# One cross-attention kernel written out as a single chain of 36 iterations, with a new order of its steps

## Chip, cores and metric

The kernel runs on one core of a Trainium2 chip. The metric is the device time of one execution in microseconds (us). Before the change three runs took 3789.72, 3795.87 and 3796.15 us; the median is 3795.87.

## What is computed

Inputs are `x` (32 sequences of 100 rows of 128 numbers) and `ctx_1024` (32 contexts of 1444 rows of 128), all float32. Each sequence passes four layers, and its result has the shape of `x`:

```
layer 0: x += attention(rms_norm(x)) over itself, 16 heads of 64, with rotary positions, causal inside segments
         of 64, plus 16 learned and 16 pooled-context keys;   x += silu(g) * a @ ff_w2   (gated FFN)
layer 1: q, k, v = x @ Wq.T, ctx @ Wk.T, ctx @ Wv.T;  16 heads of 8, softmax over 1444 keys
         x = layernorm(x + out @ Wo.T) * gamma + beta
layer 2: x += attention(ln1(x)) over itself;  x += attention(ln2(x), ctx), 16 heads of 8, 1444 keys
         x += (lin * gelu * sigmoid(1.702 gelu)) @ Wff2       (gated FFN on ln3(x))
layer 3: x += softmax(x @ ctx.T) @ ctx
```

The two cross-attentions over 1444 keys, in layers 1 and 2, are most of the work.

## The kernel before

One sequence is cut into 14 streams, and each stream has a lag, in iterations (`LAGS`, line 61). Iteration i does `local` (layer 0) for sequence i; `prep1`, `stacks1` and `maxima1` (keys, values, and row maxima of layer 1) for sequence i-1; `cross1`, `pv1` (scores and weighted values of layer 1, then layer 2's self-attention) and `keys2` for i-2; `queries2`, `stacks2`, `values2`, `maxima2`, `cross2`, `pv2` (layer 2's cross-attention) for i-3; `final` (layer 2's FFN, layer 3) for i-4. So 32 sequences need 36 iterations: four fills, in which not all streams are live, 28 full ones, and four drains.

In an iteration every engine gets its own list of steps. A stream is a Python generator that yields a tick ahead of each step. `place` (line 133) looks the tick up in the table `PLACES`, by the iteration's kind (`fill0` to `fill3`, `loop`, `drain1` to `drain4`), engine and stream, and `merged` (line 137) issues the steps of all live streams in the order of their places. The places are numbers in microseconds, but to the kernel they are only an order: what waits for what is set by semaphores. The table `loop` has 276 places on TensorE, 152 on VectorE, 150 on ScalarE, 35 on GpSimd and 28 on SyncE. Between iterations of one chain there is no barrier, and an engine starts its next list as soon as its waits allow. `was` and `left` (lines 1388 and 1394) are waits on the iteration before; the first iteration of a chain has none of them.

All DMAs are issued by SyncE, in order, and a wait of SyncE holds up all that is behind it. Its steps are: load `x` and the context (`local`), load it again for `prep1`, `cross1` (the copy that `keys2` reads), `cross2` and `final`; park the three bfloat16 parts of queries and keys in DRAM (`q_parts`, `k_parts`; `park_queries` line 1434, `park_keys` line 1448) and read them back stacked (`q_stack`, `k_stack`; lines 1439 and 1453); store the row maxima (line 1460); store the result.

Steps that the prediction speaks of. TensorE: `scores` (line 1651, tile `unit`, 96 per iteration on two alternating banks), `row_scores` (1614, tile `rowmax`), `values` (1679, tile `pv_acc`), the transposes (1593), the keys of layer 2 (1604), the last matmul of layer 0's FFN (1792, `local` tick 71). ScalarE: the exponential of a score tile (2016, tile `prob`). VectorE: the maximum of a `rowmax` bank (2219, tile `mx`), `split_queries` (2194; tile `qf`, written at line 2200 for layer 1 and 2202 for layer 2), whose first wait is for the parking of the last queries, since both layers use one set of tiles; and `normed` (2151), which writes `xs_cross` at line 2170 twice per iteration. GpSimd: the reciprocal root of each norm (2471) and `key_piece` (2477), which splits keys into parts in three instructions per piece.

A chain ends in a barrier of all engines that also clears the semaphores (line 2588). Ahead of it SyncE waits until its own DMAs have landed (`closing`). The four fills are one chain; the 28 full iterations are a loop of seven passes over a chain of four; the four drains are a chain.

Of the kernel before, what the change touches and what calls it, by code (L numbers as in the profile page):

```python
# [32 lines left out]
B, T, S, D = 32, 100, 1444, 128  # L33
# [84 lines left out]
PRE = max(LAGS.values())  # L118
CHAIN = 4
# [405 lines left out]
        "sync": {  # L525
            "prep1": (
                [0.2, 12, 50, 58],
                [3.262, 22.15, 54.296, 61.496]),
            "local": (
                [0],  # L530
                [3.862]),
            "final": (
                [0.3, 37],
                [5.062, 108.342]),
            "queries2": (
                [5],
                [6.862]),
            "stacks2": (
                [7, 12.5, 24, 30, 35.5, 47],
                [10.75, 17.95, 23.95, 40.856, 41.456, 50.096]),  # L540
            "cross1": (
                [14],
                [21.55]),
            "maxima2": (
                [22.55, 36.5, 50.45, 64.4],
                [27.55, 53.696, 63.296, 64.129]),
            "maxima1": (
                [19.85, 32, 44.15, 56.3],
                [73.603, 110.742, 111.342, 111.942]),
            "stacks1": (  # L550
                [77.7, 89.1, 100.5, 111.9],
                [74.203, 77.803, 89.166, 104.742]),
            "keys2": (
                [105],
                [108.942]),
# [16 lines left out]
            "final": (  # L572
# [17 lines left out]
            "local": (  # L590
# [48 lines left out]
            "local": (  # L639
# [18 lines left out]
        },  # L658
        "vector": {
            "final": (  # L660
                [0.05, 0.1, 0.15, 0.2, 2.2, 4.5, 7, 9, 11, 17, 25.5, 29, 36],
                [0.668, 2.503, 8.106, 8.788, 11.672, 18.628, 20.43, 22.35, 23.78, 28.238, 41.499, 67.098, 67.661]),
            "queries2": (
                [0, 2, 2.5, 4],
                [1.752, 3.122, 4.021, 5.059]),
# [2012 lines left out]
```

## Time and profile before

| | |
|---|---|
| median of three runs | 3795.87 us |
| the profiled execution | 3799.29 us |
| its span, first to last instruction | 3797.5 us |
| barriers at (L2588) | 354.7, 804.2, 1254.0, 1703.6, 2152.8, 2606.1, 3055.9, 3506.2 and 3796.5 us |
| TensorE, weight loads, VectorE, ScalarE, GpSimd busy | 91%, 64%, 81%, 69%, 37% of the span |
| mean granted clock of TensorE | 0.975 |

Busy time is the union of an engine's instructions; idle time is put down to what ended the wait. PE is TensorE, PEld its weight loads, DVE VectorE, ACT ScalarE, POOL GpSimd, SP SyncE; a q behind the name is the engine's sequencer. L1675 is line 1675. Names of tiles stand without their numbers. A granted clock of 1.00 is 2.4 GHz, 0.50 is 1.2 GHz.

### The profile page before, as it was taken

Reading aid. Unit: us, or ns where it says so; the run is one execution under the profiler, and the core shown is the slowest. Engines: PE = TensorE matmul, PEld = TensorE weight load, DVE = VectorE, ACT = ScalarE, POOL = GpSimd, SP = SyncE. Lnnn points to the kernel's source line nnn. Section 1 sums busy time; section 2 is a strip of 40 time slices with the busy share of each in tenths; the row PEclk is TensorE's granted clock in tenths of the full one; section 3 lists DMA queues with packets and bytes.
Section 4 is the critical chain, followed back from the end, with each engine's and each line's share of the span. In section 5 each row is a group of like instructions: output and inputs, shape, how many; then the busy total and the mean of one; then the engine's idle time right before and its main releaser. Section 6 shows DMA issues by size and latency. Waiting matters only on the chain. (4 is left out here: it accounts for less than half of the span.)

```text
span 3797.5 us, 116816 instructions
## 1 busy us (share of the span) xinstructions
PE 3450.6 (91%) x44960; PEld 2427.1 (64%) x44960; DVE 3065.5 (81%) x6918; ACT 2608.1 (69%) x5697; POOL 1422.1 (37%) x2026
## 2 busy tenths in 40 slices
PE   3789999989999899989999899998999989998987
PEld 2456666666666666666666666666666666666654
DVE  2678888888888888878888788887888888887863
ACT  1456777767777777767777677776777777776663
POOL 2543443433444333344343344333344433334210
PEclk9989999999999999999999999999999999999997
DMA  2243334434334344433444433444433434343432
GB/s 81 63 98 109 85 98 119 113 106 111 103 88 111 108 113 108 114 85 99 119 113 109 109 103 79 119 109 106 112 103 92 107 108 113 105 121 89 101 93 45
DMA packets 229122, 386.27 MB, mean 102 GB/s; under 512 B 120294, under 2 KB 129240, under 8 KB 228428
## 3 DMA queue, kind: packets, MB, share of 16 engines
q1 hardware_dynamic: 228556, 378.63, 37.8%
q8 instruction: 367, 6.01, 0.7%
q14 instruction: 199, 1.63, 0.2%
HBM read 300.72 MB, written 77.53 MB: 100 GB/s over the span
## 5 line engine op out<-in xcount | busy, mean ns | idle before, releaser
L2016 ACT ACTIVATE prob<-unit 128x400 f32<-128x400 f32 x3072 | 1425.0, 504 | 598.7 <-PE unit L1675 578.2
L2219 DVE TENSOR_REDUCE mx<-rowmax 128x1 f32<-128x481 f32 (+3 forms) x2496 | 1544.5, 649 | 163.4 <-PE rowmax L1635 153.8
L1675 PE MATMUL unit<-q_stack,k_stack 128*128 128x200 bf16 x6144 | 916.2, 254 | 103.1 <-PEq L2588 53.9
L1635 PE MATMUL rowmax<-khi,q_rows 128*128 128x481 bf16 (+3 forms) x2496 | 861.2, 374 | 62.4 <-DVE mx L2219 42.1
L1675 PEld LDWEIGHTS unit<-q_stack,k_stack 128*128 128x128 bf16 x6144 | 511.9, 99 | 492.2 <-issue 222.0
L1692 PE MATMUL pv_acc<-prob,v_aug 128*9 128x100 f32 x24576 | 628.1, 250 | 5.6 <-issue 2.8
L1692 PEld LDWEIGHTS pv_acc<-prob,v_aug 128*9 128x9 f32 x24576 | 503.7, 91 | 109.3 <-issue 64.5
L1635 PEld LDWEIGHTS rowmax<-khi,q_rows 128*128 128x128 bf16 (+1 forms) x2496 | 244.9, 101 | 316.3 <-DVE mx L2219 253.6
L2488 POOL TENSOR_TENSOR kf<-kf,khi 128x481 f32<-128x481 f32 (+1 forms) x192 | 212.5, 1107 | 363.9 <-ACT kf L1974 357.1
L2032 ACT ACTIVATE rope_b<-bank_l 32x404 f32<-32x404 f32 x512 | 254.9, 498 | 30.9 <-PE bank_l L1736 18.9
L2514 POOL TENSOR_TENSOR wide<-rope_a,rope_b 128x100 f32<-128x100 f32 x256 | 101.5, 397 | 366.0 <-DVE rope_b L2323 353.7
L2492 POOL TENSOR_TENSOR klo<-kf,kmid 128x481 bf16<-128x481 f32 (+1 forms) x192 | 212.0, 1104 | 15.4
L2519 POOL TENSOR_TENSOR kbd<-rope_a,rope_b 64x101 f32<-64x101 f32 x512 | 202.7, 396 | 40.1
L2531 POOL TENSOR_TENSOR sm<-sm,stat_local 100x468 f32<-100x468 f32 x128 | 123.7, 966 | 149.0 <-DVE stat_local L2340 148.7
L2471 POOL TENSOR_TENSOR stat_queries<-stat_queries,minus_half 100x1 f32<-100x1 f32 x32 | 17.6, 549 | 386.9 <-DVE stat_queries L2163 386.9
L2525 POOL TENSOR_TENSOR sm<-sm,stat_local 100x468 f32<-100x468 f32 x128 | 123.7, 966 | 85.8 <-DVE stat_local L2328 81.8
L1736 PEld LDWEIGHTS bank_l<-xnT,w_qkv 128*128 128x128 f32 x1024 | 135.2, 197 | 30.2 <-issue 13.5
L2561 POOL TENSOR_TENSOR sm<-sm,stat_cross 100x400 f32<-100x400 f32 x128 | 107.2, 857 | 109.1 <-DVE stat_cross L2395 109.1
L1736 PE MATMUL bank_l<-xnT,w_qkv 128*128 128x101 f32 x1024 | 137.7, 279 | 9.9 <-DVE rope_a L2321 9.6
L2001 ACT ACTIVATE pv<-pv_acc 9x400 f32<-9x400 f32 x128 | 63.4, 495 | 115.7 <-PEq L2588 68.2
L1985 ACT ACTIVATE v_aug<-bank_s 128x512 f32<-128x512 f32 (+1 forms) x192 | 108.1, 563 | 45.6 <-PE bank_s L1611 44.8
L1750 PE MATMUL bank_l<-kbd,wide 128*100 128x234 f32 x512 | 126.4, 370 | 6.0 <-DVE sm L2337 4.8
(197 smaller groups left out, 5852.8 us busy)
## 6 DMA issues: line engine op xcount, KB each, us to landing
k_stack<-k_parts SPq DMA_DIRECT2D x1536, 90.2 KB, 3.3
ctxT<-in_ctxT SPq DMA_DIRECT2D x160, 722.0 KB, 5.3
k_parts<-khi SPq DMA_DIRECT2D x64, 361.0 KB, 2.7
k_parts<-kmid SPq DMA_DIRECT2D x64, 361.0 KB, 3.4
k_parts<-klo SPq DMA_DIRECT2D x64, 361.0 KB, 3.9
ctxN<-in_ctx_main SPq DMA_DIRECT2D x32, 704.0 KB
q_stack<-q_parts SPq DMA_DIRECT2D x768, 12.5 KB
q_stack<-mrow SPq DMA_DIRECT2D x128, 0.8 KB
```

The costliest lines, as they stand in the source:

```text
L1635: mm(rowmax[0:w, (n + L) % 2, 0:cw], flat[:, t * P:t * P + w], kpart[L, "hi"][:, at:at + cw], start=True, stop=True).then_inc(*up(f"max{L} ...
L1675: last = mm(unit[:, u % 2, i * 2 * T:(i + 1) * 2 * T], k_stack[:, p, at:at + P], qs[:, 2 * p * T:2 * (p + 1) * T], start=True, stop=True)
L1692: last = mm(pv_acc[32 * j:32 * j + VW, g * T:(g + 1) * T], v_aug[L][:, c, VW * h:VW * (h + 1)], prob[ring(L, u)][:, j * T:(j + 1) * T], st ...
L1736: last = mm(bank("qk", n)[:, (2 * i + j) * W:(2 * i + j + 1) * W], w_qkv[:, at + p * P:at + (p + 1) * P], xnT[:], start=True, stop=True)
L1750: last = mm(bank("score0", g)[0:T, i * 2 * KEYS0:(i + 1) * 2 * KEYS0], qT0[:, p, :], kbd0[:, p].rearrange("p j k -> p (j k)"), start=True, ...
L2016: nc.scalar.activation(prob[ring(L, u)][:], unit[:, u % 2, 0:GROUP * T], ACT.Exp, scale=scale).then_inc(*up(f"prob{L}", 1))
L2032: last = nc.scalar.activation(rope_b[into, n % 2], bank("qk", n)[out_of, 0:4 * W].rearrange("p (i w) -> p i w", i=2), ACT.Copy)
L2219: v.tensor_reduce(mx[L][0:w, t, s:s + 1], rowmax[0:w, (n + L) % 2, 0:K_CUTS[s][1]], AX.X, ALU.max).then_inc(*up(f"max{L}_read", 1))
L2488: g.tensor_tensor(f, f, hi, ALU.subtract).then_inc(*up(f"k{L}_r", 1))
L2492: g.tensor_tensor(lo, f, mid_, ALU.subtract).then_inc(*up(f"k{L}_lo", 1))
L2519: g.tensor_tensor(kbd0[q, p, j, 0:W], ra[q, W:2 * W], rb[q, W:2 * W], ALU.add).then_inc(*up("roped", 1))
L2525: g.tensor_tensor(d, d, by_head(sta[0:T, 32 + 4 * n:36 + 4 * n]), ALU.mult).then_inc(*up("prob0", 1))
```

## The change

`CHAIN` and the loop go. One chain holds all 36 iterations, each with its own table as before; `live` gives the sequences that are in flight in each. There is then one barrier, at the end, the `closing` waits stand in the last iteration only, and the sequence's number is a constant in each DMA. The table `loop` is replaced on all engines. The tables of fills and drains are as they were.

```diff
-CHAIN = 4
...
-        chain(*[(f"fill{start}", {stream: start - lag for stream, lag in LAGS.items() if lag <= start}) for start in range(PRE)])
-        with nc.Fori(0, (B - PRE) // CHAIN, hint_back_edge=True) as r:
-            chain(*[("loop", {stream: r * CHAIN + (PRE + n - lag) for stream, lag in LAGS.items()}) for n in range(CHAIN)])
-        chain(*[(f"drain{end}", {stream: B - 1 + end - lag for stream, lag in LAGS.items() if lag >= end}) for end in range(1, PRE + 1)])
+        def live(step):
+            return {stream: step - lag for stream, lag in LAGS.items() if 0 <= step - lag < B}
+
+        kinds = [f"fill{n}" for n in range(PRE)] + ["loop"] * (B - PRE) + [f"drain{n}" for n in range(1, PRE + 1)]
+        chain(*[(kind, live(step)) for step, kind in enumerate(kinds)])
```

The new order on SyncE, in full (the first list of a pair holds the steps' ticks, the second their places):

```diff
     "loop": {
         "sync": {
+            "local": ([0], [0.415]),
+            "queries2": ([5], [5.044]),
             "prep1": (
                 [0.2, 12, 50, 58],
-                [3.262, 22.15, 54.296, 61.496]),
-            "local": ([0], [3.862]),
+                [6.844, 41.2, 50.2, 57.4]),
             "final": (
                 [0.3, 37],
-                [5.062, 108.342]),
-            "queries2": ([5], [6.862]),
+                [7.444, 91.084]),
             "stacks2": (
                 [7, 12.5, 24, 30, 35.5, 47],
-                [10.75, 17.95, 23.95, 40.856, 41.456, 50.096]),
-            "cross1": ([14], [21.55]),
+                [9.244, 27.772, 37, 40.6, 43, 46.6]),
             "maxima2": (
                 [22.55, 36.5, 50.45, 64.4],
-                [27.55, 53.696, 63.296, 64.129]),
+                [27.172, 36.4, 59.8, 76.007]),
+            "cross1": ([14], [59.2]),
             "maxima1": (
                 [19.85, 32, 44.15, 56.3],
-                [73.603, 110.742, 111.342, 111.942]),
+                [77.207, 85.084, 104.937, 105.537]),
             "stacks1": (
                 [77.7, 89.1, 100.5, 111.9],
-                [74.203, 77.803, 89.166, 104.742]),
+                [85.684, 91.684, 95.284, 101.337]),
-            "keys2": ([105], [108.942]),
+            "keys2": ([105], [89.284]),
         },
```

Of the other engines, the places that the text uses:

| engine, stream, tick | what | place before | place now |
|---|---|---|---|
| tensor, local, 71 | last matmul of layer 0's FFN | 107.068 | 105.817 |
| tensor, cross1, 88 | last matmul of layer 2's self-attention | 108.262 | 104.82 |
| tensor, maxima1, 55.62 | last transpose of row maxima | 109.818 | 104.63 |
| tensor, cross1, 63 | transpose of the second `xs_cross` | 77.341 | 72.284 |
| tensor, keys2, 98 | first keys of layer 2 | 74.237 | 76.964 |
| vector, cross1, 62 | second `xs_cross` | 77.093 | 72.036 |
| vector, prep1, 10 | `split_queries(1)` | 15.755 | 13.947 |
| vector, queries2, 4 | `split_queries(2)` | 5.059 | 4.477 |
| vector, cross2, 8 | copy `x4_kept` | 60.938 | 80.68 |
| vector, local, 71.5 | last adds of `local` | 108.225 | 106.761 |
| scalar, keys2, 98.7 | first keys of layer 2 out of PSUM | 76.479 | 78.196 |
| gpsimd, cross1, 61 | reciprocal root for the second `xs_cross` | 76.453 | 70.888 |
| gpsimd, keys2, 99.5 | first piece of `key_piece(2, ...)` | 77.677 | 79.394 |

## Rows read from the trace of the kernel before

**Rows 1.** The page, part 1: busy us (share of the span) and instructions.
```profile
PE 3450.6 (91%) x44960; PEld 2427.1 (64%) x44960; DVE 3065.5 (81%) x6918; ACT 2608.1 (69%) x5697; POOL 1422.1 (37%) x2026
```

**Rows 2.** Stretches without barrier, two iterations each: us, busy (instructions), clock, DMA share, GB/s.
```profile
916.30:1138.00 221.70, 210.19 (x2812) 148.61 (x2812) 191.10 (x433) 162.84 (x357) 88.38 (x126) 1.00 0.41 108
...
sum 663.60, PE 629.24 PEld 445.79 DVE 572.95 ACT 488.11 POOL 265.15; mean PE 209.75 PEld 148.60 DVE 190.98 ACT 162.70 POOL 88.38
```

**Rows 3.** The same view over six passes of the loop, PE's busy time first.
```profile
806.00:3507.50 2701.50, 2525.57 (x33721) 1791.06 (x33722) 2288.42 (x5185) 1951.98 (x4273) 1061.21 (x1512) 0.99 0.40 106
```

**Rows 4.** Waits of TensorE in these six passes: us in total, times, longest.
```profile
PE unit L1675 <- PEq L2588: 51.7, 7, 7.8
PE rowmax L1635 <- DVE mx L2219: 28.5, 99, 0.7
PE unit L1675 <- ACT prob L2016: 26.8, 86, 0.4
PE bank_c L1593 <- DVE xs_cross L2170: 24.8, 24, 1.2
PE bank_s L1593 <- DVE qf L2200: 11.6, 12, 2.4
...
PE pv_acc L1692 <- issue: 0.2, 1, 0.2
```

**Rows 5.** Timeline over one barrier: start, us, engine, line, operation, [idle before, releaser].
```profile
798.46 0.27 PE L1593 MATMUL bank_s<-ident,mxm 128*3 128x128 f32 x1 [0.25 <-DVE mxm L2230]
...
801.65 0.56 SPq L1471 DMA_DIRECT2D q_stack<-mrow  x1
...
806.01 0.84 PE L1675 MATMUL unit<-q_stack,k_stack 128*128 128x200 bf16 x4 [7.27 <-PEq L2588]
```

**Rows 6.** Timeline behind the barrier after the fills.
```profile
355.88 0.84 PE L1675 MATMUL unit<-q_stack,k_stack 128*128 128x200 bf16 x4 [2.22 <-PEq L2588]
```

**Rows 7.** Instruction queue 8 in one pass, then in six: packets, MB, share.
```profile
q8 instruction: 46, 0.75, 0.8%
...
q8 instruction: 276, 4.52, 0.8%
```

**Rows 8.** Timeline around the two norms xs_cross of one iteration.
```profile
1102.38 0.35 DVE L2170 TENSOR_SCALAR xs_cross<-x,stat_cross 100x128 f32<-100x128 f32 x1
...
1104.78 1.21 DVE L2170 TENSOR_SCALAR xs_cross<-x,stat_cross 100x128 f32<-100x128 f32 x1
...
1104.81 1.10 POOL L2488 TENSOR_TENSOR kf<-kf,khi 128x482 f32<-128x482 f32 x1
...
1106.05 0.30 PE L1593 MATMUL bank_c<-ident,xs_cross 100*128 100x100 f32 x1 [1.19 <-DVE xs_cross L2170]
```

**Rows 9.** DMA issues of two stretches (KB, us to landing), and qf's waits.
```profile
ctxT<-in_ctxT SPq DMA_DIRECT2D x3, 722.0 KB, 6.7
...
q_parts<-qlo SPq DMA_DIRECT2D x1, 25.0 KB, 7.3
...
q_parts<-qlo SPq DMA_DIRECT2D x1, 25.0 KB, 4.1
...
  DMA q_parts<-qlo: 15.9, 14
```

**Rows 10.** Timeline of TensorE: one iteration's first score, its end, the next one's first.
```profile
1026.87 0.50 PE L1675 MATMUL unit<-q_stack,k_stack 128*128 128x200 bf16 x4
...
1135.23 0.90 PE L1792 MATMUL bank_l<-w_ff,hid 114*100 114x128 f32 x6
...
1137.95 0.50 PE L1675 MATMUL unit<-q_stack,k_stack 128*128 128x200 bf16 x4
```

**Rows 11.** Waits of SyncE in the six passes: us in total, times, longest.
```profile
SPq L1560 <- PE bank_s L1923: 301.2, 24, 16.1
```

More of the change, by code:

```diff
@@ L525 @@
         "sync": {
+            "local": (
+                [0],
+                [0.415]),
+            "queries2": (
+                [5],
+                [5.044]),
             "prep1": (
                 [0.2, 12, 50, 58],
-                [3.262, 22.15, 54.296, 61.496]),
-            "local": (
-                [0],
-                [3.862]),
+                [6.844, 41.2, 50.2, 57.4]),
             "final": (
                 [0.3, 37],
-                [5.062, 108.342]),
-            "queries2": (
-                [5],
-                [6.862]),
+                [7.444, 91.084]),
             "stacks2": (
                 [7, 12.5, 24, 30, 35.5, 47],
-                [10.75, 17.95, 23.95, 40.856, 41.456, 50.096]),
+                [9.244, 27.772, 37, 40.6, 43, 46.6]),
+            "maxima2": (
+                [22.55, 36.5, 50.45, 64.4],
+                [27.172, 36.4, 59.8, 76.007]),
             "cross1": (
                 [14],
-                [21.55]),
-            "maxima2": (
-                [22.55, 36.5, 50.45, 64.4],
-                [27.55, 53.696, 63.296, 64.129]),
+                [59.2]),
             "maxima1": (
                 [19.85, 32, 44.15, 56.3],
-                [73.603, 110.742, 111.342, 111.942]),
+                [77.207, 85.084, 104.937, 105.537]),
             "stacks1": (
                 [77.7, 89.1, 100.5, 111.9],
-                [74.203, 77.803, 89.166, 104.742]),
+                [85.684, 91.684, 95.284, 101.337]),
             "keys2": (
                 [105],
-                [108.942]),
+                [89.284]),
         },
@@ L650 @@
                  108, 108.95, 109.9, 110.85],
[4 rows of a table removed]
[8 rows of a table added]
             "keys2": (
                 [98.7, 100.7, 102.7],
[1 row of a table removed]
[1 row of a table added]
         },
         "vector": {
+            "queries2": (
+                [0, 2, 2.5, 4],
+                [1.016, 2.725, 3.344, 4.477]),
             "final": (
                 [0.05, 0.1, 0.15, 0.2, 2.2, 4.5, 7, 9, 11, 17, 25.5, 29, 36],
[L662 to L665, printed above, removed]
+                [1.642, 3.951, 7.524, 9.359, 13.087, 15.247, 16.949, 19.517, 21.707, 24.559, 38.672, 68.874,
+                 69.045]),
             "local": (
@@ L701 @@
                 [0.2],
-                [2.482]),
+                [1.747]),
+            "local": (
[3 rows of a table added]
             "final": (
                 [1.2],
-                [9.519]),
-            "local": (
[3 rows of a table removed]
+                [10.09]),
             "prep1": (
                 [13, 47, 49, 51],
[1 row of a table removed]
+                [36.923, 39.971, 42.876, 54.028]),
             "cross1": (
                 [58, 61, 73, 74.8, 76.6, 78.4],
[1 row of a table removed]
+                [67.528, 70.888, 93.16, 94.072, 97.21, 98.122]),
             "keys2": (
                 [99.5, 101.5, 103.5],
[1 row of a table removed]
+                [79.394, 82.299, 85.201]),
         },
```

152 rows, old and new, of tables are left out of this document.

## The prediction

> **What bounds the kernel now.** I read the page first. TensorE is busy for 3450.6 of 3797.5 us, 91%, VectorE for 81% and ScalarE for 69% [rows 1]. A bound of 91% leaves two questions: how the missing 9% is spread, and what it is made of.
>
> The view by stretches answers the first. Six iterations that have no barrier in them or at their ends take 663.60 us, 110.60 each, at a granted clock of 1.00; TensorE is busy for 629.24 of that, 104.87 each, so it idles 5.73 us per iteration, and VectorE works 572.95 / 6 = 95.5 us [rows 2]. The stretch of six passes of the loop (four iterations each, plus the barrier) takes 2701.50 us, 450.25 per pass [rows 3]. Four times 110.60 is 442.40, so one barrier costs 450.25 - 442.40 = 7.85 us. TensorE is the bound, and a time below 104.87 per iteration isn't to be had by order alone.
>
> The waits of TensorE over those six passes answer the second question [rows 4]. The longest is the barrier itself, 51.7 us in 7 waits, 7.4 us each. Then 28.5 for VectorE's row maxima, 26.8 for ScalarE's exponentials, 24.8 (24 times, once per iteration) for the norm xs_cross, 11.6 for the queries qf, 8.3, 6.5 and 6.0 for three small ones. Without the barrier these are 112.5 us over 24 iterations, 4.7 each; the rest of the 5.73 are gaps under the view's threshold.
>
> The barrier in order of time [rows 5]: TensorE starts its last matmul at 798.46, SyncE issues its last small DMA at 801.65, and TensorE starts again at 806.01 after 7.27 us idle. SyncE has to see its DMAs landed (the `closing` waits) before the barrier opens. The barrier after the fills costs less, 2.22 us of idle TensorE [rows 6].
>
> **Part 1: no loop, no barriers.** Eight inner barriers go: one after the fills, seven at the ends of the passes (the ninth, at the program's end, stays). Seven times 7.85 is 55.0 us and the first gives about 2, together 57. The 7.85 hold the 7.4 of idle and some half-clock time behind it: the stretch with barriers shows a clock of 0.99 [rows 3] where the inner iterations show 1.00 [rows 2], after TensorE had stood still for 7 us. What is late once the barrier is gone: at an inner junction TensorE's next score matmul follows its last transpose at 1137.95 without any wait shown [rows 10], so nothing takes the place. Waits on the previous iteration now also stand at the eight junctions, as they already do at 21 others inside the passes, where they cost what rows 2 hold. The `closing` waits for landings go with it; their buffers' readers wait for the same DMAs an iteration later.
>
> What the unrolling adds is code: 28 iterations instead of 4. The trace bounds its cost. The larger instruction queue moved 0.75 MB in one pass and 4.52 in six [rows 7], six times as much, so the loop's body is fetched anew in every pass already, and straight code fetches the same amount. The lower bound is a gain (no branch), the upper one is the loss of one exposed fetch per block, and TensorE's waits name the issue side with 0.2 us in 24 iterations [rows 4]. I take zero. The Trainium skill (Runtime: NRT & Kernel Launch, section Instruction fetch mechanics) says that fetch is sequential and mostly hidden and that a taken branch breaks the prefetch; the trace agrees on the first half (0.75 MB per pass, 0.2 us of waits for it); no row here parts the branch from the barrier that it follows.
>
> **Part 2: the new order.** The work is the same, so the per-iteration time lies between 104.87 (no wait left) and something above 110.60 (new waits). Two of the old waits I can follow through the diff.
>
> *xs_cross.* The second norm of cross1 takes VectorE 1.21 us, the first, same instruction and shape, 0.35; during the slow one GpSimd runs kf - khi, 1.10 us, begun 0.03 us after it. TensorE waits 1.19 us for the result [rows 8], in each of 24 iterations. In the old table VectorE's step stands at 77.1 and GpSimd's first piece of keys2 at 77.7, released by ScalarE's step at 76.5; in the new one they stand at 72.0 and 79.4 (ScalarE 78.2), seven apart, and on GpSimd nothing but the reciprocal root that it waits for stands right ahead. The collision goes: 1.21 - 0.35 = 0.86 at least, up to all 1.19. The Trainium skill (SBUF — State Buffer, section Who interferes with whom) says that VectorE and GpSimd share one port pair as a lock, and that a tensor_scalar can need it. By that rule new collisions are possible too: the copy x4_kept (step cross2 8, new place 80.7) falls into the first new piece of keys2, up to 1.1 us on VectorE alone; VectorE idles 110.6 - 95.5 = 15 us per iteration, so I price it at nothing.
>
> *qf.* VectorE's split_queries(1) must wait until the parked queries of layer 2 have landed: 15.9 us in 14 waits, and TensorE behind it 11.6 us [rows 4, 9], 0.48 per iteration on average. These 25 KB transfers take 7.3 us when SyncE issues them behind four large loads; later in the same iteration, behind one, they take 4.1 [rows 9]. The diff puts them first: queries2 at 5.04 on SyncE, the loads at 6.84 and 7.44 (before: loads at 3.3 to 5.1, queries2 at 6.86). With 4.1 the last one, issued near 6.5, lands near 10.6 and is wanted at 13.9; with 7.3 it lands at 13.8. The wait goes: 0.48.
>
> Those two are worth 0.86 to 1.19 and 0.48, 1.3 to 1.7 us. That alone gives 110.6 - 1.67 = 108.9. For the two largest waits, row maxima and exponentials (28.5 + 26.8 = 55.3 us, 2.3 per iteration), the diff moves dozens of steps, and I can't add them up. Here I use the table itself, as an order whose spread can be checked. In the old table the FFN's last matmul (tensor, local 71) stands at 107.07; in the trace of one iteration it starts at 1135.23 - 1026.87 = 108.36 after the first score, 1.3 late, with the slow norm and a 0.6 us wait for qf in it, and the next iteration starts at 1137.95, 111.08 after [rows 10]. The new table's last TensorE step is that same matmul at 105.82; it takes 0.90, giving 106.72. Add the old 1.3 less the 0.86 and 0.6 that go, and some 0.3 for junction and less slack: 106.9 to 107.3. Without any of the subtraction it is 108.0. I take 107.2: TensorE idles 2.3 us instead of 5.7. This is nearer to the lower row bound than to the upper; both ends stay in the range.
>
> **The sum**, against the profiled execution (span 3797.5, time 3799.3): 57 for the barriers, 28 x (110.6 - 107.2) = 95 for the order, together 152, giving a time of 3647. The profiled run is 3.4 above the median of 3795.9, so against the median 3644. Fills and drains keep their own orders.
>
> **Rivals.**
> 1. *Only the followed waits go* (108.9 per iteration): 57 + 28 x 1.7 = 105, time 3691. For it: these are the only ones I can price from rows. Against: the table lost 4 us of length. Chance 0.14.
> 2. *The order is worth nothing*, 110.6 stays, other steps become late in turn: 57 saved, 3739. For it: VectorE is busy 95.5 us and any new queueing there shows up on TensorE. Chance 0.07.
> 3. *Nearly no wait stays*, 104.9 to 106: 28 x 5.1 = 143 plus 57, time 3596. Against: score and exponential alternate on two banks, which the order changes little. Chance 0.05.
> 4. *Slower: the load for keys2.* ctxT for cross1 moves on SyncE from 21.55 to 59.2, behind the parking of layer 1's keys, which waits for GpSimd. TensorE's keys2 wants it at 76.96, and a load takes 6.7 us [rows 9]. SyncE may be 11 us late without loss. Since the barriers give 57 / 28 = 2.04 per iteration, slower begins at 112.64, 5.4 above 107.2: when the issue comes 16.5 us late. At 18 late the iteration takes 114.1 and the kernel 28 x 1.5 = 41 more than before, 3837. For it: one SyncE wait reached 16.1 us [rows 11]. Against: it was a wait for the scores sc3, before which SyncE had issued all that was due. Chance 0.03.
> 5. *The chain doesn't hold as one*: an instruction fetch or a counter costs as much as the barriers gave, with time within 0.2% or just above. The junctions in rows 10 speak against it. Chance 0.01.
>
> The forecast has 0.70, with its own range 3622 to 3668 (106.4 to 108.0 per iteration). The range for 8 in 10 reaches half of rival 1: 3618 to 3698. Two runs of this kernel differ by up to 0.17%, so I count within 0.2% (7.6 us) as the same. Faster: 0.70 + 0.14 + 0.07 + 0.05 = 0.96; same 0.01; slower 0.03.
>
> **What would show it.** Waits on the barrier must vanish from TensorE's list, and the clock stay at 1.00 across all 28 iterations; else part 1 is wrong. The distance of VectorE's last adds should be even, 107.2, with no 118 (450.25 - 3 x 110.60) every fourth. Both xs_cross norms should take 0.35, and no wait for q_parts stand before qf. TensorE's busy time per iteration should stay 104.9: were it lower or higher, the order would act through the matmuls themselves, which I have not allowed for. A TensorE wait on ctxT at keys2 would be rival 4; larger waits on row maxima than 1.2 us per iteration would be rival 2.

## The result, and the profile after

The changed kernel takes 3604.22 us (median of four runs, 3602.47 to 3604.68) against 3793.92 for the kernel before in the same comparison: a ratio of 0.9500, interval 0.9484 to 0.9517. The forecast was 3644, and the time lies below its range of 3618 to 3698. It went the way that was forecast: 190 us were gained where 152 were forecast, which puts the time next to rival 3 (3596).

Part 1 of the page, after [rows 1]:

```profile
PE 3378.3 (94%) x44960; PEld 2439.9 (68%) x44960; DVE 3013.0 (84%) x6918; ACT 2622.3 (73%) x5697; POOL 1420.2 (39%) x2026
```

The instructions are as many as before, yet TensorE is busy for 72 us less. Part of that is clock (0.975 on average before, 0.987 after), but not all, as the next views show. The prediction took busy time for the work itself. The view by stretches over 24 full iterations, the kernel before first (its stretch holds six barriers), then the kernel after; the columns are the stretch, its length, then each engine's busy time with its instructions, TensorE's first [rows 2, 3]:

```profile
554.75:3256.79 2702.04, 2525.76 (x33722) 1790.93 (x33721) 2288.44 (x5185) 1952.01 (x4273) 1061.19 (x1512) 0.99 0.40 106
```

```profile
536.96:3079.58 2542.62, 2472.04 (x33732) 1807.18 (x33724) 2244.12 (x5185) 1964.02 (x4273) 1059.30 (x1512) 1.00 0.44 112
```

After, an iteration takes 2542.62 / 24 = 105.94 us, TensorE busy for 103.00, idle for 2.94. Forecast were 107.2, 104.9 and 2.3. The granted clock is 1.00 over the stretch. (Before, 105.24 of busy time per iteration includes lower clock behind six barriers; the prediction's 104.87 comes from iterations without one [rows 2].)

TensorE's waits in that stretch of after: us in total, times, longest. All line numbers named so far are one higher than before, so L1676 is the old L1675 [rows 4]. (`place` and `merged` stand at lines 1172 and 1176 of the kernel before, not at 133 and 137.)

```profile
PE unit L1676 <- ACT prob L2017: 29.3, 72, 0.6
PE bank_c L1594 <- DVE xs_queries L2171: 11.3, 24, 0.8
PE bank_s L1594 <- DVE junk_final L2271: 6.3, 23, 0.3
PE bank_s L1906 <- DVE hT_final L2180: 4.9, 23, 0.2
PE bank_s L1594 <- DVE junk_final L2191: 4.0, 24, 0.2
PE pv_acc L1693 <- issue: 0.6, 1, 0.6
PE rowmax L1636 <- DVE q_rows L2213: 0.4, 2, 0.2
```

The waits for the barrier, the row maxima, xs_cross and qf are gone. The wait for exponentials is no shorter (29.3 us, 26.8 before). Four waits in the first quarter of an iteration, 3 to 26 us into it, are new or renamed: xs_queries, hT_final and the two for junk_final, 26.5 us together. The second xs_cross has lost its slow case. The view by tile gives minimum, median and maximum in ns [rows 8]:

```profile
L2171 DVE TENSOR_SCALAR xs_cross<-x,stat_cross x48: 335/338/340, 633.1 to 3072.7; 100x128 f32<-100x128 f32 x48
```

### The profile page after: what moved, and what is told of

It reads as the page before. It is cut to its first block and busy times, and to the rows that moved or that the text cites. A ratio compares the mean times of both kernels' runs of the same rounds, so it can differ in the third digit from the quotient of the medians.

```text
span 3602.7 us, 116399 instructions
## 1 busy us (share of the span) xinstructions
PE 3378.3 (94%) x44960; PEld 2439.9 (68%) x44960; DVE 3013.0 (84%) x6918; ACT 2622.3 (73%) x5697; POOL 1420.2 (39%) x2026
## 5 line engine op out<-in xcount | busy, mean ns | idle before, releaser
L1676 PE MATMUL unit<-q_stack,k_stack 128*128 128x200 bf16 x6144 | 882.4, 251 | 55.6 <-ACT prob L2017 42.4
L1636 PE MATMUL rowmax<-khi,q_rows 128*128 128x481 bf16 (+3 forms) x2496 | 841.6, 373 | 15.7 <-DVE mx L2220 9.3
L1676 PEld LDWEIGHTS unit<-q_stack,k_stack 128*128 128x128 bf16 x6144 | 520.3, 98 | 361.1 <-ACT prob L2017 146.5
L2472 POOL TENSOR_TENSOR stat_local<-stat_local,minus_half 100x1 f32<-100x1 f32 x64 | 35.5, 555 | 230.2 <-DVE stat_local L2164 230.2
```

The lines of the kernel that those rows point to most:

```text
L1636: mm(rowmax[0:w, (n + L) % 2, 0:cw], flat[:, t * P:t * P + w], kpart[L, "hi"][:, at:at + cw], start=True, stop=True).then_inc(*up(f"max{L} ...
L1676: last = mm(unit[:, u % 2, i * 2 * T:(i + 1) * 2 * T], k_stack[:, p, at:at + P], qs[:, 2 * p * T:2 * (p + 1) * T], start=True, stop=True)
```

## Experiments

"Per iteration" is always the mean over the 24 full iterations from the sixth to the thirtieth mark, a mark being one VectorE instruction that each iteration has once (the addition at line 2348 of the kernel before). Idle is the length less TensorE's busy time. A stall here is a matmul ahead of which TensorE stood idle, however short; the column gives them per iteration. The edits shift the line numbers a little: L1674 to L1677 are the same line of the score matmuls. The table holds what the texts below use.

| kernel | time | per iteration | TensorE busy | idle | stalls |
|---|---|---|---|---|---|
| before (six barriers in it) | 3793.9 | 112.59 | 105.24 | 7.34 | 23.3 |
| e1: one chain, old order | 3727.1 | 110.37 | 104.73 | 5.65 | 23.6 |
| e3: e1 with SyncE's new lists | 3711.0 | 109.74 | 104.48 | 5.26 | 22.1 |
| e4: e1 without the collision | 3704.5 | 109.49 | 104.70 | 4.78 | 23.7 |
| e2: loop and barriers, new order | 3650.1 | 107.24 | 103.54 | 3.70 | 14.0 |
| after | 3604.2 | 105.94 | 103.00 | 2.94 | 14.2 |
| e5: after with more stalls | 3839.4 | 113.09 | 103.97 | 9.13 | 21.4 |
| e8: after with SyncE's old lists | 3756.0 | 111.66 | 105.02 | 6.64 | 13.4 |
| e10: e8 with a short tail | 3614.0 | 106.51 | 103.12 | 3.39 | 14.5 |

### The two parts apart

e1 has the chain of the change with the table `loop` of before; e2 has the loop and the barriers of before with the new table:

```diff
 e1:  chain(*[(kind, live(step)) for step, kind in enumerate(kinds)])      # with PLACES["loop"] of before
 e2:  with nc.Fori(0, (B - PRE) // CHAIN, hint_back_edge=True) as r: ...   # with PLACES["loop"] of after
```

> One chain of 36 iterations as after the change, but with the full iteration's old order on all engines (part 1 alone). Theory A (the barriers were priced right, 57 us; the 38 us missed are all in the order): 3737, an iteration of 110.4 to 110.6, TensorE busy 104.9 of it. Theory B (the barriers were worth more than 57, since each also cooled the clock and upset the iteration behind it): 3700 to 3720 with the same 110.6 inside. Theory C (without barriers the old order runs faster in itself): below 110.0 per iteration.

Measured: 3727.12 us beside 3795.29 for the kernel before in the same comparison, ratio 0.9821 (0.9805 to 0.9837), 110.37 per iteration with 104.73 busy. Theory C falls, the old order is what it was. The time lies between A and B: the barriers were worth 68, 11 more than priced. By stretches of the spans, e1's is 71.4 us shorter, 14.4 more than the forecast 57:

```profile
546.46:3195.45 2648.99, 2513.47 (x33722) 1783.03 (x33721) 2293.16 (x5185) 1952.22 (x4273) 1062.93 (x1512) 1.00 0.41 108
```

- In the 24 iterations 2702.04 - 2648.99 = 53.1, where the prediction's six barriers make 47.1. The difference is about 1.0 per barrier, or four times 110.60 - 110.37: the iterations between the barriers were 0.23 longer than those of e1, and no run shows why.
- Behind the thirtieth mark 10.0, where one barrier made 7.85. The half-clock time in the drains falls from 69 to 52 us there.
- Ahead of the sixth mark 8.3, where 2 was forecast. Of this 5.8 lie ahead of the first barrier, in code that both kernels share: the fourth fill's mark stands at 325.1 before and 319.3 in e1, and in the other kernels with the same fills between 316.0 and 324.8.

So 5.8 of the 14.4 us are scatter of the fills, and 8.6 lie with the barriers. In the medians, where the excess is 11 and not 14.4, the same split can't be made exactly.

TensorE's waits over e1's 24 iterations, those that the texts below use:

```profile
PE unit L1674 <- ACT prob L2015: 29.8, 94, 0.4
PE bank_c L1592 <- DVE xs_cross L2169: 28.6, 24, 1.2
PE rowmax L1634 <- DVE mx L2218: 26.7, 95, 0.4
PE bank_s L1592 <- DVE qf L2199: 7.1, 10, 1.5
```

> The loop of seven passes with its barriers as before, with the new order (part 2 alone). Theory A: inside a pass 105.9 per iteration and about 7.9 per barrier, a pass of 431.3, so 3794 - 7 x (450.3 - 431.3) = 3661. Theory D (new order and long chain need each other: its table ends later on SyncE's DMAs, so the barrier costs more): a barrier of 10 or more, 3675 or above.

Measured: 3650.13 us, ratio 0.9624 (0.9608 to 0.9640). Both theories missed, on the same side: with the new order a barrier is cheaper, not dearer. TensorE's waits in e2 over 24 iterations:

```profile
PE unit L1677 <- ACT prob L2018: 30.7, 74, 0.9
PE unit L1677 <- PEq L2590: 22.9, 6, 4.7
```

The wait at the barrier is 3.8 us each, where it was 7.4 [rows 4]. One barrier in order of time:

```profile
779.12 0.90 PE L1794 MATMUL bank_l<-w_ff,hid 114*100 114x128 f32 x6
779.35 0.56 SPq L1473 DMA_DIRECT2D q_stack<-mrow  x1
783.73 0.84 PE L1677 MATMUL unit<-q_stack,k_stack 128*128 128x200 bf16 x4 [3.70 <-PEq L2590]
```

From SyncE's last issue to TensorE's next matmul it is 4.4 us, the same as before (801.65 to 806.01 [rows 5]). What changed is when that last issue comes: 0.2 us after TensorE begins its last run of matmuls, where it came 3.2 us after (801.65 against 798.46). By their places the new lists have the parking of keys 20 us and the store of the result 17 us earlier, and SyncE is no longer late at the end of a pass. That these steps are the cause is read from the two traces; no run parts them from the rest of the order.

The parts alone give 68 and 145, together 213, and the change 190: the 23 us between are what the new order saves at the barriers themselves, (7.4 - 3.8) x 7 = 25 by TensorE's waits. The barrier after the fills isn't among the seven; it costs 2.22 us of idle TensorE in both kernels.

### The two waits that the prediction followed

e3 takes e1 and SyncE's new lists alone. e4 takes e1 alone and lets GpSimd's first piece of layer 2's keys wait for the second xs_cross:

```diff
                     if L == 2 and n == 0:
                         left(pool_eng, "k1_parked")
                         other(pool_eng, "prep1", "k1_parked", 48)
+                        if "cross1" in batches:
+                            pool_eng.wait_ge(*nth("xs_cross1", 2))
```

> As e1, but SyncE's lists alone are the new ones: queries of layer 2 parked ahead of the large loads. By the prediction's step the wait of qf goes, 0.48 per iteration, 13 us less than e1, and the iterations become even. Rival: SyncE's new order is made for the other engines' new order and holds up old steps (its row-maxima stores come later than wanted): equal to e1 or slower, by waits of TensorE on k_stack or q_stack.

Measured: 3710.99 us, 16 less than e1. VectorE's wait for q_parts, 11.4 us in e1, is not in the list at all, and the iterations without a clock drop lie between 109.7 and 110.2 where e1's lie between 109.7 and 111.7. The step held, with 0.63 per iteration for the 0.48 forecast, though e3 changes all of SyncE's lists and not the parking alone. Of the 0.63, 0.39 is idle and 0.25 is busy time, with 1.5 stalls less.

> As e1, but GpSimd's first piece of layer 2's keys also waits for the second xs_cross, so the two can't run side by side. If the shared stretch is what made xs_cross 1.21 us long, it takes 0.35 and TensorE's wait of 1.19 shrinks by 0.87 at least. Theory I (a wait costs the idle time that the profile shows): 0.87 to 1.19 less per iteration, 24 to 33 us less than e1, TensorE's busy time unchanged at 104.9. Theory R (a stall also costs the tail of the matmul ahead of it, which the profile counts as busy, some 0.17): if the stall goes altogether, about 1.36 per iteration, 38 us, and TensorE's busy time falls by 0.1 to 0.2.

Measured: 3704.46 us, 23 less than e1, 0.88 per iteration. The tile view over 23 iterations, e1 and then e4:

```profile
L2169 DVE TENSOR_SCALAR xs_cross<-x,stat_cross x46: 346/776/1241, 644.3 to 3075.0; 100x128 f32<-100x128 f32 x46
```

```profile
L2169 DVE TENSOR_SCALAR xs_cross<-x,stat_cross x46: 345/346/348, 644.4 to 3055.4; 100x128 f32<-100x128 f32 x46
```

One of two norms took 1.21 us in e1 and none does in e4, with nothing else changed but the time at which GpSimd starts. So running side by side with GpSimd made it slow. This agrees with the port pair that the Trainium skill describes (SBUF — State Buffer, section Who interferes with whom). TensorE's wait for xs_cross in 24 iterations of e4:

```profile
PE bank_c L1592 <- DVE xs_cross L2169: 7.8, 24, 0.3
```

It shrinks from 28.6 to 7.8 us but stays a stall each time, and busy time stays too (104.73 and 104.70). That is what both theories expect while the stall is there, so e4 does not part them.

### What a stall costs

Does a stall also show in the time that the profile counts as busy? e7 is a program of its own. Its TensorE part, in short:

```python
for i in range(600):  matmul(banks[:, i % 2], w, k)                  # free
for size, groups in ((4, 150), (2, 300)):
    for g in range(groups):
        for i in range(size):  matmul(banks[:, i % 2], w, k)
        # VectorE writes 4 columns when the last one is done; TensorE waits for that
```

> Another program that computes nothing of the reference: it copies x to the output and runs on TensorE 600 matmuls of the row maxima's shape (128x128 by 481 columns, bf16) without a wait, then 150 groups of 4 and 300 groups of 2, with a wait for a small VectorE instruction behind each group. Start to start without waits: 0.202 to 0.204 us. Theory R: the time of a group is its matmuls times 0.203 plus the idle time that the profile shows plus 0.17, in both group sizes, and TensorE's busy time per matmul is larger the smaller the group (0.245 at 4, 0.29 at 2, for 0.203 free). Theory I: group time less idle is 0.81 and 0.41, busy time per matmul 0.203 throughout.

The view by stretches, one stretch of each section (free, groups of four, groups of two); the first three columns are the stretch, its length and TensorE's busy time with its matmuls:

```profile
20.00:120.00 100.00, 100.00 (x494) 48.08 (x493) 0.00 (x0) 0.00 (x0) 1.00 0.10 27
130.00:300.00 170.00, 142.55 (x578) 44.51 (x576) 8.99 (x145) 0.00 (x0) 1.00 0.00 0
310.00:530.00 220.00, 165.98 (x572) 32.45 (x572) 17.67 (x286) 0.00 (x0) 1.00 0.00 0
```

Two groups of two in order of time; the columns are the start, the length, and the idle time ahead:

```profile
310.06 0.58 PE L46 MATMUL banks<-k,w 128*128 128x481 bf16 x2 [0.19 <-DVE mark L59]
310.83 0.58 PE L46 MATMUL banks<-k,w 128*128 128x481 bf16 x2 [0.19 <-DVE mark L59]
```

The same matmul is busy for 100.00 / 494 = 0.202 us in a free stream, 142.55 / 578 = 0.247 in groups of four and 165.98 / 572 = 0.290 in groups of two. A group of two takes 0.77 from start to start. Two free matmuls are 0.405 and the idle time shown is 0.19; the other 0.17 stands in the busy time. It is the tail of the last matmul: it takes 0.37 from start to end (a single rowmax matmul in the kernel's timelines shows 0.37 to 0.39), but the next could have started 0.20 after it. Groups of four give the same: 170 / 144 = 1.18 from start to start, less 0.81 and 0.19. Theory R is shown, with 0.17 per stall at both group sizes, and theory I falls.

The same in the kernel itself:

```diff
                     if u >= 2:
-                        pe.wait_ge(*nth(f"prob{L}", u - 1))
+                        pe.wait_ge(*nth(f"prob{L}", u if u % 6 == 5 else u - 1))
```

> The kernel after, but every sixth score unit of TensorE waits for the exponential of the unit just ahead of it instead of the one before that. The work is the same, up to 16 stalls per iteration are added to the 14.2 there. Theory R (the profile counts the tail of the matmul ahead of a stall as busy, about 0.165 us that a next matmul would have used): TensorE's busy time per iteration rises with the number of stalls, by 0.16 to 0.17 each, so 12 more stalls make 102.95 into about 105. Theory I (busy time is the work and stays): 102.95 within 0.1, and all of the loss stands as idle time.

Measured (one run): 3839 us, 113.09 per iteration. Stalls rise from 14.2 to 21.4, busy time from 103.00 to 103.97, so 0.97 / 7.2 = 0.135 each; the same work is busy longer, as R says, and by four fifths of its figure. The net number of new stalls was 7, not 12: ahead of scores there are 11 more (16 waits were made stricter), and elsewhere 4 fewer. Ten iterations of e5 at a clock of 1.00:

```profile
1000.00:2130.00 1130.00, 1038.22 (x14015) 746.20 (x14018) 937.79 (x2158) 825.84 (x1778) 440.04 (x630) 1.00 0.40 105
```

And the sum of four stretches of the kernel after, six iterations each, also at 1.00:

```profile
sum 2541.20, PE 2470.80 PEld 1806.22 DVE 2243.90 ACT 1964.02 POOL 1059.30; mean PE 617.70 PEld 451.55 DVE 560.98 ACT 491.00 POOL 264.82
```

That is 103.82 of busy time for each iteration of e5 and 2470.80 / 24 = 102.95 for one of after; by this pair it is 0.12 per stall. So the tail is seen in the kernel too, at 0.12 to 0.135 against e7's 0.17.

### SyncE's part in the new order

e8 is the kernel after with SyncE's old lists. e10 is e8 with three steps put where the new lists have them:

```diff
-            "local": [0], [3.862]     "final": [0.3, 37], [5.062, 108.342]     "keys2": [105], [108.942]
+            "local": [0], [0.415]     "final": [0.3, 37], [5.062, 91.084]      "keys2": [105], [89.284]
```

> The kernel after, but with SyncE's old lists; the other four engines keep the new order. If SyncE's share of the gain is the wait of qf alone, as between e1 and e3 (16 us): 3604 + 13 to 20 = 3617 to 3624, with VectorE's wait for q_parts back and the iterations uneven. Rival (SyncE's new order is needed by the new places of the others: the load of x, wanted 5.6 us earlier, or the context that keys2 reads): 3640 or more, with waits of TensorE or VectorE on those loads.

Measured: 3755.96 us, ratio 0.9902 (0.9876 to 0.9927): the rival was right. SyncE's lists are worth 16 us under the old order of the other engines and 152 under the new one. VectorE's and TensorE's waits over 24 iterations of e8:

```profile
DVE junk_local L2160 <- DMA x<-in_x: 95.2, 24, 4.9
...
PE bank_s L1594 <- DVE junk_final L2271: 101.2, 24, 5.3
```

One case of it in order of time, the issue of the load on SyncE's queue and the norm that waits for it:

```profile
1242.09 0.32 SPq L1481 DMA_DIRECT2D x<-in_x  x1
...
1245.96 0.29 DVE L2160 CUSTOM_DVE_ANT_0 junk_local<-x 100x128 f32<-100x128 f32 x1 [4.69 <-DMA x<-in_x]
```

The new table has VectorE's norm of layer 0 (`local`, tick 2) at place 3.573, where the old one had 9.414. The old SyncE issues the load of x behind the store of the result, the parking of keys and the last row maxima of the iteration before, 3.8 us after VectorE's start, and it lands 3.9 us later. VectorE stands still, and behind it in its list is the division junk_final, for which TensorE waits 4.2 us in each iteration. The granted clock falls with it: 0.97 over the stretch in e8, 1.00 in after.

> As e8 (new order with SyncE's old lists), but three of SyncE's steps stand where the new lists have them: the load of x comes first in an iteration, and the store of the result and the parking of layer 2's keys come at 91 and 89 instead of at the iteration's end. In e8 SyncE issues the load of x 3.8 us after VectorE begins its list, behind these, and VectorE waits 4.0 us for it. If that tail is the cause of e8's loss, the iteration falls from 111.8 back to 105.9 to 106.8 and the time to 3605 to 3630, with at most the wait of qf left. Rival: it is the other steps of SyncE's old lists (row-maxima stores, stacked keys, the context for keys2): still above 3700, with x in time and another wait in its place.

Measured (one run): 3614 us, 106.51 per iteration. Three steps out of 28 bring back 142 of the 152 us; the rival falls. The same two lines in the kernel after:

```profile
1305.98 0.45 SPq L1481 DMA_DIRECT2D x<-in_x  x1
1309.67 0.28 DVE L2160 CUSTOM_DVE_ANT_0 junk_local<-x 100x128 f32<-100x128 f32 x1
```

The load is issued at 1305.98 and used at 1309.67, 3.7 us later and without a wait; in e8 the norm started 3.9 us after the issue, on the landing. So this place is tight.

### Two attempts to go on

Both move one step of the kernel after away from a stall at the beginning of an iteration. e6 puts TensorE's transpose of xs_queries behind the next pair of scores, e11 ScalarE's copies of pv behind two exponentials:

```diff
 e6:   tensor "queries2": [2, 3]        -[2.973, 3.678]     +[3.47, 3.95]
 e11:  scalar "final":    [0.1, 1, ...] -[-0.26, 4.953, ...] +[1.2, 4.953, ...]
```

> The kernel after with one step moved: TensorE's transpose of xs_queries and the projection behind it come one pair of scores later, since the transpose waits 0.43 us for VectorE in each iteration while scores could go. If the stall is filled: 0.2 to 0.4 us less per iteration, 5 to 11 us less than after. Rival: the pair of scores has its own wait there, for ScalarE, so the stall only changes its name: equal to after within 3 us, or slower, since layer 2's queries come later.

> The kernel after with one step of ScalarE moved: the two copies out of the pv bank (1.02 us) stand behind the first two exponentials of an iteration instead of ahead of them. TensorE waits 0.58 us for the first exponential there. If ScalarE's copies are what makes it late: 0.2 to 0.5 us less per iteration, 3590 to 3599. Rival: the copies then hold up the values of the next layer, or the transposes that read pv: the same 105.9 or more.

> The changed kernel again, on the chip of this call, as the ground for e10 and e11: 3600 to 3608, 105.9 us per iteration, TensorE busy 102.95 of it.

Measured: e6 3609.17 (0.9513), e11 3612.07 (0.9528), the kernel after beside e11 3603.18 (0.9509). Both are a little slower, by 0.26 and 0.30 us per iteration, and both times the rival was right. In e6 the wait for xs_queries went and waits for hT_queries (9.4 us) and a longer one for junk_final (10.8 for 6.3) came; in e11 the wait for exponentials grew from 29.3 to 54.0. The stalls early in an iteration are handed around among ScalarE, VectorE and TensorE; none of the kernels here is faster than the one after.

## Why the prediction was wrong

*Part 1, barriers: right in kind, 57 for 68.* The waits on the barrier are gone, the clock is 1.00, and nothing took their place. The price per barrier was some 1.0 us too low inside the passes and 2.1 at the last one, where the half-clock time that a barrier leaves in the drains was not counted; the rest is scatter of the fills (e1).

*Instruction fetch at zero: right* for the kernel after (one wait of 0.6 us in 24 iterations).

*xs_cross and qf: right.* Each was undone by itself: 0.88 and 0.63 per iteration, for 0.86 to 1.19 and 0.48. The copy x4_kept, for which a new collision was thought possible, takes 0.22 to 0.23 us in all 32 cases.

*The order, 95 for 123 us: this is the step that failed*, in the term for TensorE's busy time. The prediction took 104.87 us per iteration as a floor of work that no order changes ("TensorE's busy time per iteration should stay 104.9"), and added 2.3 of idle time to it. The iteration never came below that floor, 105.94 being above it; what fell was the busy time itself, to 103.00. In the number of 104.87 every stall had put the tail of a matmul (e7, e5). Between e1 and after the stalls fall from 23.6 to 14.2, and 7.0 of these 9.4 stood ahead of row-maxima matmuls. At e7's 0.17 each that is 1.6 of the 1.73 us by which busy time fell, at e5's 0.135 it is 1.27. Taken stall by stall from both traces (the length of the matmul ahead of it, less the usual distance to the next one where there is no stall) the tails are 3.60 us per iteration in e1 and 2.19 in after, 0.15 each, so 1.4. The other 0.1 to 0.5 is left open (waits shorter than a tail would do it, and leave no gap to count).

*The idle time of 2.3: missed to the other side.* It is 2.94. The row maxima's waits went altogether (26.7 us in e1, none in the list of after), more than was expected of them; the exponentials' did not move (29.8 and 29.3); and four waits behind the first norms came. The reading of the table's spread (106.9 to 107.3) had no term for either. It also took off 0.6 us for the wait of qf, which was VectorE's; TensorE waited 0.3 there in that iteration, and with 0.3 the reading gives 107.2. Together: 107.2 came out 1.3 above the measured iteration, since it kept 1.9 of busy time that went and left out 0.6 of idle time that stayed. The two misses are of opposite sign, so part of the error cancelled, by luck. Rival 3 had nearly the right time, by a mechanism that wasn't the one: it let nearly all waits go and kept 104.87.

*SyncE's order* was priced at the wait of qf, 0.48. Under the new order it carries 152 us (e8). The prediction looked for a SyncE danger at the context for keys2 (rival 4); the tight place was the load of x, the first row of the same diff.

## What to carry to other kernels

Don't take an engine's busy time for a floor. In TensorE's number every stall hides the tail of the matmul ahead of it, 0.12 to 0.17 us here, so price a stall as idle time plus tail, and look for the floor in start-to-start times of a stretch without stalls. What SyncE issues at the end of an iteration is ahead of the next one's first load; a queue in order belongs to the same plan as the engines, and its worth can't be read from the order that it had before. When two parts of a change are measured alone, their gains needn't add: here a better order had made the barriers cheaper.

## What the runs showed that was not expected

TensorE's instruction fetch, priced at nothing, seems not to be always hidden. In e10 TensorE has six waits on the issue side, 9.6 us together, and from the eighth of the 24 iterations on every third one is 1.8 to 3.6 us longer than its neighbours. TensorE's waits over 24 iterations of e10:

```profile
PE pv_acc L1693 <- issue: 9.6, 6, 2.2
```

One case in order of time, the run of the values' matmuls in two pieces with the wait between them:

```profile
1308.68 0.69 PE L1693 MATMUL pv_acc<-prob,v_aug 128*9 128x100 f32 x20
1311.55 1.02 PE L1693 MATMUL pv_acc<-prob,v_aug 128*9 128x100 f32 x20 [2.17 <-issue]
```

And the instruction queue in the 0.2 us around 1309.1, by packets, MB and share:

```profile
q8 instruction: 1, 0.02, 30.6%
```

One block of 0.02 MB starts there, and TensorE goes on some 2.5 us after. Each of e10's eight waits of this kind over 0.5 us in fills and full iterations has such a block starting 2.2 to 2.6 us ahead of its end. Six of them lie in the run of 48 short matmuls of the values, the other two within two groups of matmuls behind it. That it is the block which TensorE waits for is read from this coincidence alone. In the kernel after this occurs once, for 0.6 us. Where the edge of a block falls would be a matter of the code's layout; this was not tried.

The 4.2 us that TensorE is idle in each iteration of e8 show the other price of a wait: the clock is 0.97, with 171 us of half-clock time between the fills and the drains, where the kernel after has 3.4. TensorE's busy time per iteration is 105.02 there, 2.0 more than in the kernel after, with fewer stalls (13.4 for 14.2), so those 2.0 us are put down to the clock.
